# An eigensolver and a two-layer graph network: another leaf sweep on GpSimd, one relu moved to ScalarE, four normalizations placed earlier

## The chip, the cores and the metric

One core of one Trainium2 chip. The time is the device time of one execution in microseconds; the median of three executions is compared. Engines: TensorE (PE in the rows; PEld are its weight loads), VectorE (DVE), ScalarE (ACT), GpSimd (POOL) and SyncE (SP), which issues the transfers.

## The reference

`x` is 128 batches of 128 nodes with 128 features, `adj` a symmetric 128 x 128 matrix. All in float32.

```python
h = relu(layernorm(x));  x = x + L0(h, adj)
h = relu(layernorm(x));  x = x + L1(h, adj)

def L0(f, A):                       # spectral layer
    L_norm = d_inv_sqrt * (diag(deg) - A) * d_inv_sqrt
    _, U = eigh(L_norm)             # 128 x 128, the signs of the columns matter
    out = relu((U.T @ f) @ W1 + b1) @ W2 + b2
    return U @ out

def L1(x, adj):                     # graph convolution, then LSTMs over windows
    h = relu(adj @ (x @ Wg0 + bg0))
    h = relu(adj @ (h @ Wg1 + bg1))
    for p in 1..4:                  # windows of p nodes, LSTM of p steps,
        last = lstm_last(p, windows of h)    # its last state replaces
        h[:, p-1::p] = last                  # the last node of each window
    return h
```

## The kernel before, in words

**The eigenvectors.** VectorE and TensorE reduce the matrix to tridiagonal form in 127 Householder steps (`householder`). Two counts of sign changes (`sturm`) give the eigenvalues, a factorization from both ends (`twisted`) the eigenvectors, and three rounds of `REFINES` sharpen them; in each the correction is a product of TensorE with `UT` (in `mms` and `also`). What remains open is the sign of the columns, which must agree with the reference. For it the QR iteration of the first 16 x 16 block is followed.

**The leaf sweep.** After the 16th Householder step VectorE hands `d16` (16 diagonal entries) and `e16` (squares of the entries beside it), in one partition, to GpSimd with `leaf_ready`. GpSimd makes `QR_SWEEPS` = 16 sweeps over them, instruction by instruction in `tensor_tensor` (TT) and `tensor_scalar` (TS). `go` issues an instruction that counts up the semaphore `pool_q`; `op` issues one and waits for it, and so for all before it. Each sweep first sets small entries to 0, finds the live block and its shift `SIG` (lines 359 to 387); this part is shared by both kernels. Then the sweep itself follows (lines 393 to 439), which ends in new `d16` and `e16` and multiplies a sign into `PAR`. The last sweep stops after the shift. After it `leaf_sign` is raised (line 440).

**Who waits for it.** In the last round of `REFINES` TensorE's queue holds, in this order: the product with `diag3`, the wait for `leaf_sign`, the product that spreads `PAR` over the partitions (line 729, from `leaf`), and the product with `UT` (line 630). VectorE copies the parity (line 1369), uses it up to line 1377 and updates U (line 1379). The first layer's products need U. The first layernorm and its product with `W1` are done earlier, beside the eigenvectors, on ScalarE and TensorE.

**The first layer** runs over 8 rounds of 4 streams of 4 batches: a product with U, relu, `W2`, a product with UT, and the addition to X.

**The second layer** has 8 rounds too (`second_layer` on each engine); all engines go through the list `ORDER` of (slot, stream). The slots are LIN, ZED, CONV (the steps of the graph convolution), then 11 cells of `CELLS` (p, step j, first window, windows), then TURN. Streams 0 and 1 are one slot ahead of streams 2 and 3. Cells 0 and 1 belong to p = 1, 2 and 3 to p = 2, 4 to 6 to p = 3, 7 to 10 to p = 4; they are 256, 168 or 128 columns wide. In a cell TensorE makes the gates in PSUM, ScalarE takes sigmoid and tanh of them (`gates`: three gates, then the tanh of the cell before it in `ORDER`, then the last gate), VectorE multiplies (`cell`, `hidden`). The next cell of the stream needs the hidden state. With CONV VectorE puts the relu of the convolution from PSUM into `HS`, in the order of nodes by batches, so that entries next to each other in the source lie 16 bytes apart; TensorE waits for `H_ready` ahead of the stream's cell 0. ScalarE also normalizes X for the next round (`normalize`, line 549): one batch of a stream behind each of four cells, listed in `NORM_AT`.

Of the kernel before, what the change touches and what calls it, by code (L numbers as in the profile page):

```python
# [6 lines left out]
ALU = mybir.AluOpType  # L7
# [3 lines left out]
N = 128  # L11
# [13 lines left out]
GB = 4  # L25
# [32 lines left out]
def build(nc, t_in, out):  # L58
    with ExitStack() as ctx:
# [31 lines left out]
        leaf3 = sb("leaf3", [N, 17 * LEAF])  # L91
# [64 lines left out]
        NORM_AT = [c for c, (p, j, _, _) in enumerate(CELLS) if p > 2 and j][:GB]  # L156
# [49 lines left out]
        def S_(i):  # L206
# [13 lines left out]
        y16, tail, span2, span4, span8, gam, ne16, neg16, prod, ratio, gain = \  # L220
            (leaf3[LP, c * LEAF:(c + 1) * LEAF] for c in range(11))
        det, fresh, length, shrink, lift = (leaf3[LP, 11 * LEAF + c * (LEAF + 1):11 * LEAF + (c + 1) * (LEAF + 1)]
                                            for c in range(5))
# [80 lines left out]
        def _(pool):  # L304
# [38 lines left out]
            SQ, SE = pick[:, 1, 0:1], pick[:, 2, 0:1]  # L343
            go(TS(pick[:, 0, :], d16, 1.0 / LEAF, None, ALU.mult))
            go(TT(pick[:, 1, :], d16, d16, ALU.mult))
            op(TS(pick[:, 2, :], e16, 2.0 / LEAF, None, ALU.mult))
            for w in (8, 4, 2, 1):
                op(TT(pick[:, :, 0:w], pick[:, :, 0:w], pick[:, :, w:2 * w], ALU.add))
            go(TT(SIG, SIG, SIG, ALU.mult))
            op(TS(SQ, SQ, 1.0 / LEAF, SE, ALU.mult, ALU.add))  # L350
            op(TS(SIG, SIG, 1.0 / 64 - 1.0, SQ, ALU.mult, ALU.add))
            op(TS(SIG, SIG, 1e-12, None, ALU.add))
            op(TT(SQ, SIG, neg16[:, 0:1], ALU.pow))
            op(TT(SE, SQ, S(HALF), ALU.pow))
            go(TS(e16, e16, SQ, 1.0, ALU.mult, ALU.mult))
            op(TS(d16, d16, SE, 1.0, ALU.mult, ALU.mult))

            for k in range(QR_SWEEPS):
# [30 lines left out]
                if k == QR_SWEEPS - 1:  # L389
                    op(TT(am[:, 0:1], d16[:, 0:1], SIG, ALU.subtract))  # L390
                    op(TS(T0, am[:, 0:1], 0.0, -2.0, ALU.is_ge, ALU.mult))
                    break
                n_am = go(TS(am, d16, SIG, 1.0, ALU.subtract, ALU.mult))
                go(TT(det[:, 1:2], d16[:, 0:1], SIG, ALU.subtract))
                go(TT(span2[:, 1:LEAF], e16[:, 1:LEAF], e16[:, 0:LEAF - 1], ALU.mult))
                n_tail = go(TS(tail[:, 1:2], ne16[:, 0:1], 1.0, None, ALU.mult))
                pool.wait_ge(pool_q, n_am)
                n_par = go(TS(T0, am[:, 0:1], 0.0, -2.0, ALU.is_ge, ALU.mult))
                pool.wait_ge(pool_q, n_tail)
                for i in range(1, LEAF):  # L400
                    n_det = go(TS(det[:, i + 1:i + 2], det[:, i:i + 1], am[:, i:i + 1], tail[:, i:i + 1],  # L401
                                  ALU.mult, ALU.add))
                    if i < LEAF - 1:
                        n_tail = go(TT(tail[:, i + 1:i + 2], det[:, i:i + 1], ne16[:, i:i + 1], ALU.mult))
                    if i == 2:
                        go(TS(S(PAR), T0, 1.0, S(PAR), ALU.add, ALU.mult))
                    if i == 3:
                        go(TT(span4[:, 3:LEAF], span2[:, 3:LEAF], span2[:, 1:LEAF - 2], ALU.mult))
                    if i == 5:
                        go(TT(span8[:, 7:LEAF], span4[:, 7:LEAF], span4[:, 3:LEAF - 4], ALU.mult))  # L410
                    pool.wait_ge(pool_q, max(n_det, n_tail))

                n_len = go(TT(fresh[:, 1:], det[:, 1:], det[:, 1:], ALU.mult))
                go(TT(prod, det[:, 0:LEAF], det[:, 1:], ALU.mult))
                pool.wait_ge(pool_q, n_len)
                now = fresh
                for w, span in ((1, e16), (2, span2), (4, span4), (8, span8)):
                    n_lift = go(TT(lift[:, w:], now[:, 0:LEAF + 1 - w], span[:, w - 1:LEAF], ALU.mult))
                    if w == 1:
                        go(TS(length, fresh, TINY, None, ALU.add))  # L420
                        now = length
                        pool.wait_ge(pool_q, n_lift + 1)
                    else:
                        pool.wait_ge(pool_q, n_lift)
                    n_len = go(TT(length[:, w:], length[:, w:], lift[:, w:], ALU.add))
                    pool.wait_ge(pool_q, n_len)

                go(TT(shrink[:, 1:LEAF], length[:, 1:LEAF], neg16[:, 1:LEAF], ALU.pow))
                op(TT(ratio[:, 0:LEAF - 1], e16[:, 0:LEAF - 1], length[:, 0:LEAF - 1], ALU.mult))
                n_gam = go(TT(gam, prod, shrink[:, 0:LEAF], ALU.mult))  # L430
                n_ratio = go(TT(ratio[:, 0:LEAF - 1], ratio[:, 0:LEAF - 1], shrink[:, 1:LEAF], ALU.mult))
                n_gain = go(TT(gain[:, 0:LEAF - 1], length[:, 2:], shrink[:, 1:LEAF], ALU.mult))
                pool.wait_ge(pool_q, n_gam)
                n_shift = go(TT(d16[:, 0:LEAF - 1], d16[:, 1:LEAF], gam[:, 0:LEAF - 1], ALU.add))
                pool.wait_ge(pool_q, n_gain)
                go(TT(e16[:, 0:LEAF - 1], ratio[:, 0:LEAF - 1], gain[:, 0:LEAF - 1], ALU.mult))
                pool.wait_ge(pool_q, n_shift)
                go(TT(d16[:, 0:LEAF - 1], d16[:, 0:LEAF - 1], gam[:, 1:LEAF], ALU.subtract))
                op(TT(d16[:, LEAF - 1:LEAF], SIG, gam[:, LEAF - 1:LEAF], ALU.add))
# [6 lines left out]
        def _(act):  # L446
# [139 lines left out]
            def second_layer(it, more):  # L586
# [4 lines left out]
                for n, i in ORDER:  # L591
                    c = n - CELL
                    if n == LIN:
                        act.wait_ge(lin_kept[i], it + 1)
                        nc.scalar.activation(yS[i], linS[i], ACT.Relu).then_inc(y_ready[i], 1)
                    elif CELL <= n < TURN:
                        act.wait_ge(gates_ready[i], it * len(CELLS) + c + 1)
                        gates(it, c, i, (GATE_I, GATE_G, GATE_F))
                    if waiting:
                        cell_tanh(it, *waiting)  # L600
                        waiting = None
                    if CELL <= n < TURN:
                        gates(it, c, i, (GATE_O,))
                        waiting = (c, i)
                        if more and c in NORM_AT:
                            normalize(it + 1, i, NORM_AT.index(c), h1_ready)

# [259 lines left out]
        def _(dve):  # L867
# [616 lines left out]
            def second_layer(it, more, extra=None):  # L1484

                waiting = None
                for n, i in ORDER:
# [8 lines left out]
                    elif n == CONV:  # L1496
                        dve.wait_ge(conv_ready[i], it + 1)
                        V.tensor_scalar(nodes(HS[i]).rearrange("p n b -> p b n"), batches(bank[i][0]), 0.0, None,
                                        ALU.max).then_inc(H_ready[i], 1)
# [43 lines left out]
```

## Time and profile before

| | |
|---|---|
| median of 3 executions | 1431.33 us (1430.49 to 1431.35) |
| profiled execution | 1430.49 us, span 1428.8 us |
| mean granted clock of TensorE | 0.961 |
| busy TensorE / VectorE / ScalarE / GpSimd | 84% / 74% / 64% / 26% |
| GpSimd's last leaf instruction | 489.28 us |
| one round of the second layer | 94.5 us |

The busy shares are means over two halves that differ: in the first (the eigenvectors) the engines wait for each other instruction by instruction, in the second (the layers) TensorE has a long queue. Times of rows are microseconds from the start of the span unless they are marked ns. "Idle before" with an arrow names what an engine waited for.

### The profile page before, as it was taken

The numbers are of one execution on the slowest core, as the hardware profiler recorded it, in microseconds if no ns is written. First come the engines' busy times: TensorE is split into PE (matmuls) and PEld (weight loads), VectorE is DVE, ScalarE is ACT, GpSimd is POOL, SyncE is SP. The second block draws the span as 40 slices with busy tenths as digits, with TensorE's granted clock in tenths as the row PEclk, the third lists the DMA queues.
The fourth block names the chain that finished last, engine by engine and source line by source line (L and its number), as shares of the span: only waits on it lengthen the run. The fifth ranks groups of instructions, "written<-read, shape, count | busy, mean of one in ns | idle before, by whom it ended". The sixth has DMA issues, their size and how long they took to land.

```text
span 1428.8 us, 26235 instructions
## 1 busy us (share of the span) xinstructions
PE 1195.4 (84%) x7137; PEld 1074.1 (75%) x7137; DVE 1057.1 (74%) x5304; ACT 918.4 (64%) x3434; POOL 377.0 (26%) x1371
## 2 busy tenths in 40 slices
PE   5777777777706613999999999999999999999998
PEld 4666666666605512778898998998989989989897
DVE  8999999998999998677577456565564665655645
ACT  4677766666519910224795786867957768679576
POOL 0288888888888500000002000000000000000000
PEclk9999999999959965899999999999999999999999
DMA  9300000000000000231001000010010000100101
GB/s 271 98 2 1 2 1 2 1 2 2 1 0 1 2 0 1 59 89 31 1 1 30 0 15 15 0 29 0 0 29 0 15 15 0 29 0 0 30 1 31
DMA packets 43636, 28.85 MB, mean 20 GB/s; under 512 B 1520, under 2 KB 39440, under 8 KB 43536
## 3 DMA queue, kind: packets, MB, share of 16 engines
q1 hardware_dynamic: 43536, 27.81, 6.9%
q14 instruction: 73, 0.60, 0.1%
q8 instruction: 27, 0.44, 0.1%
HBM read 19.42 MB, written 8.39 MB: 19 GB/s over the span
## 4 chain that ended last, share of the span: by engine, by line
PE 62%; DVE 28%; ACT 3%; issue 2%; ACTq 0%; DVEq 0%
PE bank L837 14%; PE bank L827 10%; PE bank L832 8%; PE bank L840 8%; PE bank L638 4%; DVE PV L1155 3%; DVE PV L1225 2%; PE bank L757 2%; PE bank L809 2%; PE bank L643 2%; PE bank L801 2%; PE bank L765 2%; PE bank L795 2%; PE bank L772 2%; DVE RC L1219 2%
## 5 line engine op out<-in xcount | busy, mean ns | idle before, releaser
L576 ACT ACTIVATE BIG<-bank,bias 128x128 f32<-128x128 f32 (+2 forms) x544 | 226.7, 417 | 161.7 <-PE bank L840 102.2
L837 PE MATMUL bank<-spare,wT 128*128 128x256 f32 (+2 forms) x1408 | 311.2, 321 | 0.0
L576 ACT ACTIVATE PV<-bank,bias 128x256 f32<-128x256 f32 (+2 forms) x704 | 301.5, 431 | 0.0
L837 PEld LDWEIGHTS bank<-spare,wT 128*128 128x128 f32 x1408 | 234.8, 191 | 13.2
L827 PE MATMUL bank<-spare,wT 128*128 128x128 f32 (+2 forms) x1088 | 226.3, 319 | 4.1 <-DVE spare L1459 2.7
L1445 DVE TENSOR_TENSOR BIG<-BIG,PV 128x128 f32<-128x128 f32 (+2 forms) x192 | 62.9, 328 | 207.7 <-ACT BIG L576 207.7
L827 PEld LDWEIGHTS bank<-spare,wT 128*128 128x128 f32 x1088 | 169.5, 191 | 19.2 <-DVE spare L1459 6.1
L840 PE MATMUL bank<-spare,wT 128*128 128x128 f32 (+2 forms) x768 | 169.7, 303 | 0.0
L638 PE MATMUL bank<-ident 128*128 128x2 f32 x254 | 74.4, 363 | 85.2 <-DVE ident L983 84.1
L832 PE MATMUL bank<-spare,wT 128*128 128x128 f32 (+2 forms) x768 | 141.6, 307 | 3.7 <-DVE spare L1457 1.4
L638 PEld LDWEIGHTS bank<-ident 128*128 128x128 f32 x254 | 63.7, 311 | 96.2 <-DVE ident L983 94.8
L584 ACT ACTIVATE spare<-spare 128x256 f32<-128x256 f32 (+2 forms) x352 | 133.0, 378 | 4.2 <-DVE spare L1448 3.9
L840 PEld LDWEIGHTS bank<-spare,wT 128*128 128x128 f32 x768 | 125.2, 191 | 3.3
L1442 DVE TENSOR_TENSOR spare<-BIG,PV 128x256 f32<-128x256 f32 (+2 forms) x160 | 60.7, 379 | 86.3 <-ACT PV L576 86.2
L832 PEld LDWEIGHTS bank<-spare,wT 128*128 128x128 f32 x768 | 113.8, 191 | 14.1 <-DVE spare L1457 10.8
L465 ACT ACTIVATE sc<-bank 128x1 f32<-128x1 f32 x127 | 21.7, 171 | 109.9 <-PE bank L638 109.9
L643 PE MATMUL bank<-A,UC 128*128 128x127 f32 (+63 forms) x254 | 87.4, 441 | 4.1 <-DVE UC L948 1.2
L401 POOL TENSOR_SCALAR leaf<-leaf 1x1 f32<-1x1 f32 x225 | 82.5, 367 | 17.4
L640 PE MATMUL bank<-ident 128*128 128x126 f32 (+62 forms) x252 | 84.1, 431 | 0.0
L643 PEld LDWEIGHTS bank<-A,UC 128*128 128x128 f32 x254 | 63.5, 310 | 24.9 <-DVE UC L948 24.9
L442 POOL TENSOR_TENSOR ln<-ln,half 128x64 f32<-128x64 f32 x1 | 10.6, 10550 | 260.3 <-DVE ln L1062 260.3
L557 ACT ACTIVATE PV<-bank,b 128x512 f32<-128x512 f32 x32 | 22.0, 687 | 87.8 <-PE bank L757 87.8
(423 smaller groups left out, 2848.6 us busy)
## 6 DMA issues: line engine op xcount, KB each, us to landing
spare<-in_x SPq DMA_DIRECT2D x32, 256.0 KB, 3.7
out<-X SPq DMA_DIRECT2D x32, 256.0 KB, 2.4
spare<-in_L_gnn_Wih SPq DMA_DIRECT2D x4, 256.0 KB, 4.5
spare<-in_L_gnn_Whh SPq DMA_DIRECT2D x4, 256.0 KB, 4.0
W<-in_L_gnn_W SPq DMA_DIRECT2D x2, 64.0 KB, 2.9
Wg<-in_L_gnn_Wg SPq DMA_DIRECT2D x2, 64.0 KB, 2.4
adj<-in_adj SPq DMA_DIRECT2D x1, 64.0 KB, 1.8
X<-in_x SPq DMA_DIRECT2D x4, 0.5 KB, 17.0
```

Of the source, the lines that this page charges most:

```text
L401: n_det = go(TS(det[:, i + 1:i + 2], det[:, i:i + 1], am[:, i:i + 1], tail[:, i:i + 1], ALU.mult, ALU.add))
L576: last = nc.scalar.activation(gate_out[q][i][:, 0:T], gate(i, q, T), ACT.Tanh if q == GATE_G else ACT.Sigmoid, bias=bias[:, at:at + 1])
L584: nc.scalar.activation(tS[i][:, 0:T], cS[i][:, 0:T], ACT.Tanh).then_inc(tanh_ready[i], 1)
L638: nc.tensor.matmul(banks[7][:, 0:2], x_wide, ident[:, t:N + 1:N - t], start=True, stop=True).then_inc(s_ready, 1)
L640: nc.tensor.matmul(banks[0][:, t + 1:N], x_wide, ident[:, t + 1:N], start=True, stop=True).then_inc(xb_ready, 1)
L643: nc.tensor.matmul(banks[1][:, live(k)], u_c.to_broadcast([N, N]), A[:, live(k)], start=True, stop=True).then_inc(pb_ready, 1)
L827: last = nc.tensor.matmul(gate(i, q, T), wT[:, 0, p - 1, q * D:(q + 1) * D], xt, start=True, stop=(j == 0))
L832: last = nc.tensor.matmul(gate(i, q, T), wT[:, 1, p - 1, q * D:(q + 1) * D], hS[i][:, 0:T], start=False, stop=True)
L837: last = nc.tensor.matmul(gate(i, q, T), wT[:, 0, p - 1, q * D:(q + 1) * D], xt, start=True, stop=(j == 0))
L840: last = nc.tensor.matmul(gate(i, q, T), wT[:, 1, p - 1, q * D:(q + 1) * D], hS[i][:, 0:T], start=False, stop=True)
L1442: V.tensor_tensor(cS[i][:, 0:T], gI[i][:, 0:T], gG[i][:, 0:T], ALU.mult).then_inc(cell_ready[i], 1)
L1445: V.tensor_tensor(gI[i][:, 0:T], gI[i][:, 0:T], gG[i][:, 0:T], ALU.mult).then_inc(cell_part[i], 1)
```

## The change

Three edits. (1) In the leaf sweep the scaling of `d16` and `e16` ahead of the sweeps is gone, and the recurrence over the 16 entries is another one: before, `det` and `tail` are carried by multiply-adds and products, and one `pow` over the row divides at the end; after, each entry's pivot `am` is followed by its inverse `rho` (a `pow` with exponent -1 of one element), 15 times, with another set of row operations behind it. (2) In the second layer the relu of CONV moves from VectorE's queue to ScalarE's, as an activation with the same operands. (3) `NORM_AT` takes all cells with j > 0, no longer only those of p > 2; its first four are then cells 3, 5, 6, 8, where they were 5, 6, 8, 9.

```diff
--- before.py
+++ after.py
@@ -88,7 +88,7 @@
         BIG = sb("BIG", [N, 8 * GW])
         leaf = sb("leaf", [N, 8 * LEAF + 64])
         half = sb("half", [N, 1])
-        leaf3 = sb("leaf3", [N, 17 * LEAF])
+        leaf3 = sb("leaf3", [N, 10 * LEAF])
         leaf2 = sb("leaf2", [N, 7 * LEAF])
         U = sb("U", [N, N])
         UT = sb("UT", [N, N])
@@ -153,7 +153,7 @@
         TURN = CELL + len(CELLS)
         ORDER = [(LIN, i) for i in range(STREAMS)]             + [(n, i) for slot in range(ZED, TURN + 1) for pair, n in (((0, 1), slot), ((2, 3), slot - 1))
                for i in pair if n > LIN] + [(TURN + 1, i) for i in range(STREAMS)] + [(TURN, i) for i in (2, 3)]
-        NORM_AT = [c for c, (p, j, _, _) in enumerate(CELLS) if p > 2 and j][:GB]
+        NORM_AT = [c for c, (_, j, _, _) in enumerate(CELLS) if j][:GB]
         adj_in = sem("adj_in")
         consts = sem("consts")
         v_ = sem("v_")
@@ -217,10 +217,7 @@
         pick = leaf2[LP, 64:112].rearrange("p (c f) -> p c f", f=LEAF)
         sg = leaf[LP, 96:160]
 
-        y16, tail, span2, span4, span8, gam, ne16, neg16, prod, ratio, gain = \
-            (leaf3[LP, c * LEAF:(c + 1) * LEAF] for c in range(11))
-        det, fresh, length, shrink, lift = (leaf3[LP, 11 * LEAF + c * (LEAF + 1):11 * LEAF + (c + 1) * (LEAF + 1)]
-                                            for c in range(5))
+        rho, y16, we, we2, lift, ey, c16, gam, ne16, neg16 = (leaf3[LP, c * LEAF:(c + 1) * LEAF] for c in range(10))
         SIG, T0, R_ = (pick[:, c, 0:1] for c in range(3))
 
 
@@ -340,21 +337,6 @@
             def go(ins):
                 return q.did(ins)
 
-            SQ, SE = pick[:, 1, 0:1], pick[:, 2, 0:1]
-            go(TS(pick[:, 0, :], d16, 1.0 / LEAF, None, ALU.mult))
-            go(TT(pick[:, 1, :], d16, d16, ALU.mult))
-            op(TS(pick[:, 2, :], e16, 2.0 / LEAF, None, ALU.mult))
-            for w in (8, 4, 2, 1):
-                op(TT(pick[:, :, 0:w], pick[:, :, 0:w], pick[:, :, w:2 * w], ALU.add))
-            go(TT(SIG, SIG, SIG, ALU.mult))
-            op(TS(SQ, SQ, 1.0 / LEAF, SE, ALU.mult, ALU.add))
-            op(TS(SIG, SIG, 1.0 / 64 - 1.0, SQ, ALU.mult, ALU.add))
-            op(TS(SIG, SIG, 1e-12, None, ALU.add))
-            op(TT(SQ, SIG, neg16[:, 0:1], ALU.pow))
-            op(TT(SE, SQ, S(HALF), ALU.pow))
-            go(TS(e16, e16, SQ, 1.0, ALU.mult, ALU.mult))
-            op(TS(d16, d16, SE, 1.0, ALU.mult, ALU.mult))
-
             for k in range(QR_SWEEPS):
                 go(TT(y16[:, 0:15], d16[:, 0:15], d16[:, 1:16], ALU.mult))
                 op(TS(lift[:, 0:15], e16[:, 0:15], 1.0 / QR_EPS2, None, ALU.mult))
@@ -387,55 +369,46 @@
                 op(TT(SIG, SIG, S(OG), ALU.subtract))
 
                 if k == QR_SWEEPS - 1:
-                    op(TT(am[:, 0:1], d16[:, 0:1], SIG, ALU.subtract))
+                    op(TS(am[:, 0:1], d16[:, 0:1], SIG, 1e-15, ALU.subtract, ALU.add))
                     op(TS(T0, am[:, 0:1], 0.0, -2.0, ALU.is_ge, ALU.mult))
                     break
-                n_am = go(TS(am, d16, SIG, 1.0, ALU.subtract, ALU.mult))
-                go(TT(det[:, 1:2], d16[:, 0:1], SIG, ALU.subtract))
-                go(TT(span2[:, 1:LEAF], e16[:, 1:LEAF], e16[:, 0:LEAF - 1], ALU.mult))
-                n_tail = go(TS(tail[:, 1:2], ne16[:, 0:1], 1.0, None, ALU.mult))
-                pool.wait_ge(pool_q, n_am)
+                op(TS(am, d16, SIG, 1e-15, ALU.subtract, ALU.add))
+
                 n_par = go(TS(T0, am[:, 0:1], 0.0, -2.0, ALU.is_ge, ALU.mult))
-                pool.wait_ge(pool_q, n_tail)
-                for i in range(1, LEAF):
-                    n_det = go(TS(det[:, i + 1:i + 2], det[:, i:i + 1], am[:, i:i + 1], tail[:, i:i + 1],
-                                  ALU.mult, ALU.add))
-                    if i < LEAF - 1:
-                        n_tail = go(TT(tail[:, i + 1:i + 2], det[:, i:i + 1], ne16[:, i:i + 1], ALU.mult))
-                    if i == 2:
-                        go(TS(S(PAR), T0, 1.0, S(PAR), ALU.add, ALU.mult))
-                    if i == 3:
-                        go(TT(span4[:, 3:LEAF], span2[:, 3:LEAF], span2[:, 1:LEAF - 2], ALU.mult))
-                    if i == 5:
-                        go(TT(span8[:, 7:LEAF], span4[:, 7:LEAF], span4[:, 3:LEAF - 4], ALU.mult))
-                    pool.wait_ge(pool_q, max(n_det, n_tail))
-
-                n_len = go(TT(fresh[:, 1:], det[:, 1:], det[:, 1:], ALU.mult))
-                go(TT(prod, det[:, 0:LEAF], det[:, 1:], ALU.mult))
-                pool.wait_ge(pool_q, n_len)
-                now = fresh
-                for w, span in ((1, e16), (2, span2), (4, span4), (8, span8)):
-                    n_lift = go(TT(lift[:, w:], now[:, 0:LEAF + 1 - w], span[:, w - 1:LEAF], ALU.mult))
-                    if w == 1:
-                        go(TS(length, fresh, TINY, None, ALU.add))
-                        now = length
-                        pool.wait_ge(pool_q, n_lift + 1)
-                    else:
-                        pool.wait_ge(pool_q, n_lift)
-                    n_len = go(TT(length[:, w:], length[:, w:], lift[:, w:], ALU.add))
-                    pool.wait_ge(pool_q, n_len)
-
-                go(TT(shrink[:, 1:LEAF], length[:, 1:LEAF], neg16[:, 1:LEAF], ALU.pow))
-                op(TT(ratio[:, 0:LEAF - 1], e16[:, 0:LEAF - 1], length[:, 0:LEAF - 1], ALU.mult))
-                n_gam = go(TT(gam, prod, shrink[:, 0:LEAF], ALU.mult))
-                n_ratio = go(TT(ratio[:, 0:LEAF - 1], ratio[:, 0:LEAF - 1], shrink[:, 1:LEAF], ALU.mult))
-                n_gain = go(TT(gain[:, 0:LEAF - 1], length[:, 2:], shrink[:, 1:LEAF], ALU.mult))
+                n_rho = go(TT(rho[:, 0:1], am[:, 0:1], neg16[:, 0:1], ALU.pow))
+                pool.wait_ge(pool_q, n_par)
+                go(TS(S(PAR), T0, 1.0, S(PAR), ALU.add, ALU.mult))
+                pool.wait_ge(pool_q, n_rho)
+                for i in range(LEAF - 1):
+                    op(TS(am[:, i + 1:i + 2], rho[:, i:i + 1], ne16[:, i:i + 1], am[:, i + 1:i + 2],
+                          ALU.mult, ALU.add))
+                    op(TT(rho[:, i + 1:i + 2], am[:, i + 1:i + 2], neg16[:, 0:1], ALU.pow))
+
+                op(TT(y16, rho, rho, ALU.mult))
+                op(TT(we[:, 1:LEAF], y16[:, 1:LEAF], e16[:, 0:LEAF - 1], ALU.mult))
+                now, then = we, we2
+                for w in (1, 2, 4, 8):
+                    n_lift = go(TT(lift[:, w:LEAF], now[:, w:LEAF], y16[:, 0:LEAF - w], ALU.mult))
+                    if w < 8:
+                        go(TT(then[:, w:LEAF], now[:, w:LEAF], now[:, 0:LEAF - w], ALU.mult))
+                        now, then = then, now
+                    pool.wait_ge(pool_q, n_lift)
+                    op(TT(y16[:, w:LEAF], y16[:, w:LEAF], lift[:, w:LEAF], ALU.add))
+
+                op(TT(ey[:, 0:LEAF], e16, y16, ALU.mult))
+                op(TS(c16[:, 1:LEAF], ey[:, 0:LEAF - 1], 1.0, None, ALU.add))
+                op(TT(c16[:, 1:LEAF], c16[:, 1:LEAF], neg16[:, 1:LEAF], ALU.pow))
+                n_gam = go(TT(gam, c16, am, ALU.mult))
+                go(TT(ey[:, 0:LEAF - 1], ey[:, 0:LEAF - 1], c16[:, 1:LEAF], ALU.mult))
                 pool.wait_ge(pool_q, n_gam)
+                n_lift = go(TT(lift, gam, am, ALU.mult))
                 n_shift = go(TT(d16[:, 0:LEAF - 1], d16[:, 1:LEAF], gam[:, 0:LEAF - 1], ALU.add))
-                pool.wait_ge(pool_q, n_gain)
-                go(TT(e16[:, 0:LEAF - 1], ratio[:, 0:LEAF - 1], gain[:, 0:LEAF - 1], ALU.mult))
+                pool.wait_ge(pool_q, n_lift)
+                n_lift = go(TT(lift, lift, e16, ALU.add))
                 pool.wait_ge(pool_q, n_shift)
                 go(TT(d16[:, 0:LEAF - 1], d16[:, 0:LEAF - 1], gam[:, 1:LEAF], ALU.subtract))
+                pool.wait_ge(pool_q, n_lift)
+                go(TT(e16[:, 0:LEAF - 1], ey[:, 0:LEAF - 1], lift[:, 1:LEAF], ALU.mult))
                 op(TT(d16[:, LEAF - 1:LEAF], SIG, gam[:, LEAF - 1:LEAF], ALU.add))
             TS(S(PAR), T0, 1.0, S(PAR), ALU.add, ALU.mult).then_inc(leaf_sign, 1)
             pool.wait_ge(ln_var, 3)
@@ -593,6 +566,10 @@
                     if n == LIN:
                         act.wait_ge(lin_kept[i], it + 1)
                         nc.scalar.activation(yS[i], linS[i], ACT.Relu).then_inc(y_ready[i], 1)
+                    elif n == CONV:
+                        act.wait_ge(conv_ready[i], it + 1)
+                        nc.scalar.activation(nodes(HS[i]).rearrange("p n b -> p b n"), batches(bank[i][0]),
+                                             ACT.Relu).then_inc(H_ready[i], 1)
                     elif CELL <= n < TURN:
                         act.wait_ge(gates_ready[i], it * len(CELLS) + c + 1)
                         gates(it, c, i, (GATE_I, GATE_G, GATE_F))
@@ -1493,10 +1470,6 @@
                         dve.wait_ge(z_ready[i], it + 1)
                         V.tensor_tensor(batches(zS[i]), batches(bank[i][3]),
                                         bg1B[:].unsqueeze(1).to_broadcast([N, GB, D]), ALU.add).then_inc(z_kept[i], 1)
-                    elif n == CONV:
-                        dve.wait_ge(conv_ready[i], it + 1)
-                        V.tensor_scalar(nodes(HS[i]).rearrange("p n b -> p b n"), batches(bank[i][0]), 0.0, None,
-                                        ALU.max).then_inc(H_ready[i], 1)
                     elif CELL <= n < TURN:
                         cell(it, n - CELL, i)
                     elif n == TURN:
```

## Rows read from the trace of the kernel before

**Rows 1.** The page: busy time by engine, and GpSimd in 40 slices.

```profile
PE 1195.4 (84%) x7137; PEld 1074.1 (75%) x7137; DVE 1057.1 (74%) x5304; ACT 918.4 (64%) x3434; POOL 377.0 (26%) x1371
...
POOL 0288888888888500000002000000000000000000
```

**Rows 2.** GpSimd grouped by line, whole span: busy us, mean ns of one, idle before.

```profile
L401 POOL TENSOR_SCALAR leaf<-leaf 1x1 f32<-1x1 f32 x225 | 82.5, 367 | 17.4
L428 POOL TENSOR_TENSOR leaf<-leaf 1x15 f32<-1x15 f32 x15 | 41.8, 2787 | 1.2
...
L425 POOL TENSOR_TENSOR leaf<-leaf 1x16 f32<-1x16 f32 (+3 forms) x60 | 13.1, 219 | 4.8
...
L385 POOL TENSOR_TENSOR leaf<-leaf 1x1 f32<-1x1 f32 x16 | 8.9, 559 | 1.3
```

**Rows 3.** Timeline of GpSimd: start us, duration us, line, operation, operands.

```profile
62.04 0.10 POOL L337 MEMSET leaf<- 1x16 f32 x1
...
442.56 0.33 POOL L401 TENSOR_SCALAR leaf<-leaf 1x1 f32<-1x1 f32 x1
...
449.25 0.21 POOL L431 TENSOR_TENSOR leaf<-leaf 1x15 f32<-1x15 f32 x1
449.43 0.21 POOL L432 TENSOR_TENSOR leaf<-leaf 1x15 f32<-1x15 f32 x1
...
458.26 0.54 POOL L385 TENSOR_TENSOR leaf<-leaf 1x1 f32<-1x1 f32 x1
458.88 0.18 POOL L386 TENSOR_TENSOR leaf<-leaf 1x1 f32<-1x1 f32 x1
...
489.28 0.26 POOL L440 TENSOR_SCALAR leaf<-leaf 1x1 f32<-1x1 f32 x1
```

**Rows 4.** Lines 359 and 387: duration ns min/median/max, first and last start us.

```profile
L359 POOL TENSOR_TENSOR leaf<-leaf x16: 203/203/672, 67.6 to 479.6; 1x15 f32<-1x15 f32 x16
...
L387 POOL TENSOR_TENSOR leaf<-leaf x16: 179/179/459, 76.4 to 488.4; 1x1 f32<-1x1 f32 x16
```

**Rows 5.** Timeline of all engines where the sign is used.

```profile
572.99 0.58 PE L729 MATMUL bank<-leaf,ones 1*128 1x1 f32 x2
...
574.47 0.79 PE L630 MATMUL bank<-m,UT 128*128 128x128 f32 x2 [0.90 <-DVE m L1348]
574.54 0.15 DVE L1369 COPY sc<-bank 128x1 f32<-128x1 f32 x1
...
575.63 0.29 DVE L1379 TENSOR_TENSOR U<-U,bank 128x128 f32<-128x128 f32 x1
```

**Rows 6.** Timelines of VectorE and GpSimd beside each other, at two places.

```profile
145.19 2.80 POOL L428 TENSOR_TENSOR leaf<-leaf 1x15 f32<-1x15 f32 x1
...
145.27 0.30 DVE L986 SCALAR_TENSOR_TENSOR A<-uB,sc,A 128x82 f32<-128x82 f32 x1
...
428.92 2.29 DVE L1136 TENSOR_TENSOR PV<-dB,XG 128x2048 f32<-128x2048 f32 x1
429.25 2.12 POOL L383 TENSOR_SCALAR leaf<-leaf 1x1 f32<-1x1 f32 x1
```

**Rows 7.** A round: us, busy PE, PEld, DVE, ACT, POOL, PEclk, DMA share, GB/s.

```profile
858.90:953.40 94.50, 93.57 (x626) 86.29 (x625) 54.48 (x158) 69.94 (x221) 0.00 (x0) 1.00 0.04 11
```

**Rows 8.** The same round: groups by line and form, then the timeline.

```profile
L549 ACT ACTIVATE ahead<-X,ln 128x128 f32 x16 | 8.1, 505 | 0.0
...
L1498 DVE TENSOR_SCALAR spare<-bank 128x512 f32<-128x512 f32 x4 | 4.2, 1082 | 0.4 <-PE bank L809 0.4
...
L595 ACT ACTIVATE PV<-PV 128x512 f32<-128x512 f32 x4 | 2.5, 630 | 4.4 <-DVE PV L1490 4.4
...
872.97 0.43 DVE L1459 TENSOR_TENSOR spare<-PV,spare 128x256 f32<-128x256 f32 x1
...
873.60 0.59 PE L827 MATMUL bank<-spare,wT 128*128 128x256 f32 x2
873.80 0.47 ACT L576 ACTIVATE BIG<-bank,bias 128x256 f32<-128x256 f32 x1 [1.47 <-PE bank L837]
```

## Prediction

> **What bounds the kernel now.** I read the page first: which engine is busy, and in which of the 40 slices. TensorE is busy for 84% of the span, VectorE 74%, ScalarE 64%, and GpSimd for only 26%, all of it in one stretch from slice 1 to slice 13 [rows 1]. The kernel has two halves. Up to the last update of U at 575.63 [rows 5] an eigendecomposition is made, in which VectorE runs one long chain; behind it come the first and second layer, in which TensorE does nearly everything. GpSimd's stretch is the leaf iteration `QR_SWEEPS`, which works beside VectorE and hands over one number, the sign `PAR`, through `leaf_sign`. Nobody waits for it now. The reader's first question must be how long that stays so, since most of the diff lies there.
>
> Then the timeline of GpSimd, which gives the stretch itself: its constants are set at 62.04, the first sweep starts at 67.6 [rows 4], the last instruction before the sign at 489.28 (0.26 long, so 489.5) [rows 3]. Next the timeline around the place where the sign is used: TensorE spreads it with the product at 572.99. The product after it in TensorE's queue is at 574.47 (for it TensorE waits on VectorE's line 1348), VectorE copies the parity at 574.54 and has its use of it done before the update of U at 575.63 [rows 5]. If the sign comes at T, the product starts some 0.1 later (an estimate, the 0.08 of GpSimd's own waits below), takes 0.58, and VectorE needs another 1.1 from the copy to the update (575.63 - 574.54): T + 1.8. The update is on time when T is at most 573.8. **Cover: 573.8 - 489.5 = 84.3 us.**
>
> Last the second layer by rounds. In one of the eight rounds, 94.5 us long, TensorE is busy for 93.57, ScalarE for 69.94, VectorE for 54.48 [rows 7]. So this half is TensorE's, with small stalls.
>
> **Part 1, the leaf sweep: the old cost.** First and last start of line 359 are 67.6 and 479.6, 15 sweeps apart: 27.46 us each. From line 359 to line 387 it is 8.8 us in the first and in the last sweep [rows 4]; with the step of line 387 itself 9.1. That part stays. What is replaced took 27.46 - 9.1 = 18.4 us in each of 15 sweeps. Ahead of the sweeps, the scaling of `d16` and `e16` is removed: from the constants' end to the first sweep, 62.2 to 67.6, 5.4 us.
>
> **The new cost.** Prices of steps. An instruction that waits for the one before starts 0.08 us after that one's end (458.26 + 0.54, next at 458.88); one that doesn't wait follows 0.18 after the other's start when both are short rows (449.25, 449.43) [rows 3]. With the means of the groups [rows 2]: a scalar multiply-add of one element with two operands from memory (the form of line 401) 0.367 + 0.08 = 0.45; a `pow` of one element (line 385) 0.559 + 0.08 = 0.64; a `pow` of 15 elements (line 428) 2.787 + 0.08 = 2.87; a row operation (line 425) 0.219 + 0.08 = 0.30. A row with scalars I price as the multiply-add, 0.45. These means hold what VectorE's traffic costs GpSimd.
>
> - Head: `am` 0.45, the parity factor 0.2, the first `pow` 0.56, the product into `PAR` 0.2: 1.4.
> - The loop over i: 15 pairs of multiply-add and `pow`, each waiting for the other: 15 x (0.45 + 0.64) = 16.3. The old loop had the multiply-add on the path too, but no `pow`; its second chain (`tail`) cost a short multiply.
> - `y16` and `we`: 0.6. Four doublings: three of 0.18 + 0.18 + 0.30 and one of 0.6: 2.6.
> - `ey` 0.3, the sum in `c16` 0.4, the `pow` of 15 elements 2.87: 3.6. That one is there in both kernels.
> - Tail: seven steps of 0.18 and a last one of 0.3: 1.6.
>
> Sum 26.1, where 18.4 was. New sweep 9.1 + 26.1 = 35.2 us, 7.7 more. Fifteen make 115 us more, less 5.4: 110 us against a cover of 84.3. In places: 62.2 + 15 x 35.2 = 590, then the last short sweep: 9.1, two steps of 0.32 and 0.26, so 600. **T = 600, and the update of U comes 600 - 573.8 = 26 us later.** While GpSimd works on, TensorE stands at the wait for `leaf_sign`, the product with `UT` is queued behind it, VectorE waits for that product, and then U, UT and all 32 groups wait. No other work fills that gap: the first layer needs U. What VectorE does before 573.8 has now 26 us to spare, so a little slowing by GpSimd there is free.
>
> The bound of this term: the pair is the uncertain price. With the shorter rows of the timeline, 0.33 + 0.08 (442.56) and 0.62 (458.26), the pair [rows 3] is 1.03 in place of 1.09, the sweep 34.3, T 587 (13 us). With 10% on top of all the new part 37.8, T 639 is the far end (65); GpSimd loses most where VectorE runs its largest operations, as at 429.25, where an instruction took 2.12 [rows 6]; how it fares beside VectorE after 489.5 no row shows, so I put the likely upper end at 615.
>
> **Part 2, the relu of `CONV`, from VectorE to ScalarE.** Four in a round. On VectorE one takes 1082 ns; ScalarE's plain relu of as many elements takes 630 [rows 8]. The output is written with a stride of 16 bytes, and no ScalarE row shows that; bounds 0.63 and 1.08. The Trainium skill (SBUF — State Buffer, section SBUF: two separate sides) says that each access which crosses to a new 16-byte line pays; by that the upper bound would hold for ScalarE as well. For streams 0 and 1 ScalarE is idle (it waits for the first gates). For streams 2 and 3 the relus fall between the last gate of cell 0 and the first of cell 1, ahead of which ScalarE is idle for 1.47 us [rows 8]. Two at 0.63 fit: nothing. Two at 1.08 overrun by 0.5 to 0.7, and the tanh of stream 1, behind the relu of stream 2, makes VectorE's product of stream 1 some 0.4 late (I count it from ScalarE's queue: the gate, the relu, the tanh); it ends at 873.40 now, and TensorE wants it at 873.60 [rows 8]: 0.2 to spare, so some 0.25 a round. I take the upper bound, the row of the same access: 8 x 0.25 = 2. VectorE's 4.3 us a round go free, but it is idle 40 us in a round [rows 7], so they win nothing beyond the small stalls.
>
> **Part 3, `NORM_AT`.** The list of cells was 5, 6, 8, 9 and becomes 3, 5, 6, 8: one normalization for each stream moves from cell 9 to cell 3. It takes 505 ns [rows 8]. At cell 9 it was hidden behind gates that ScalarE had to wait for; at cell 3 it is hidden for streams 0, 2 and 3 in the same way (TensorE needs longer for a wide cell), and for stream 1 it lies ahead of the gates and tanh that cell 4 waits for, up to 0.4 later, with something like the 0.2 to spare of part 2: 0.1 to 0.2 a round, 7 rounds, about 1. If nothing is to spare, 3. The least is 0.
>
> **Sum.** 26 + 2 + 1 = 29. The profiled execution took 1430.49 (span 1428.8 and 1.7 around it), the median of three is 1431.33; I add to the median: **1460 us**.
>
> **The rivals.**
>
> *The sign still comes in time.* One mechanism: the pair of multiply-add and `pow` is short enough. It decides at a sweep of (573.8 - 62.2 - 10) / 15 = 33.4 us, that is a pair of 0.97 in place of 1.09. For it speaks only that a multiply-add can be as short as 0.41; against it that the `pow` alone takes 0.56 by sixteen executions. Then the end is not later than before but for parts 2 and 3: 1429 to 1434, not slower. Chance 6%; faster by over 0.2% (about 2.9 us, which is what a measurement of this kernel can tell) only if besides that the small stalls of the second layer go: 2 to 3%.
>
> *A `pow` shuts VectorE out.* GpSimd and VectorE hinder each other: beside line 1136 (2.29 us) a GpSimd instruction of one element took 2.12 [rows 6], where its like of line 401 takes 0.37 [rows 2]. If a `pow` held VectorE up in turn, 15 more of 0.56 in each 35 us would stretch VectorE's chain, which runs for 512 us beside GpSimd (62 to 573.8), by up to 24%; with half of its instructions concerned 61 us, end about 1495. Against it: inside the `pow` of 2.80 us at 145.19 VectorE's line 986 with two operands from memory started and took its usual 0.30 [rows 6]. The Trainium skill (SBUF — State Buffer, Who interferes with whom) has the shared pair of ports held for the whole instruction and the other engine fully blocked; by that this rival would come about, and the trace contradicts it for the `pow`. Chance 4%.
>
> *The sweeps are longer than their parts.* Beside VectorE's work after 489.5 GpSimd may stall more than the means of its lines hold: T 615 to 635, time 1475 to 1495. For it: the 2.12 of the last rival. Against: the means already hold stalls of that kind. Chance 12%.
>
> *The second layer turns ScalarE-bound.* If the moved relus and normalizations push ScalarE over TensorE in the narrow cells, each round loses 1 to 2 us: 1468 to 1476. For: ScalarE is 74% busy in a round and would be at 77 to 79%. Chance 8%.
>
> My forecast, sign late by 13 to 41 us, 70%.
>
> **Range and chances.** Forecast alone: 1446 to 1476. To leave out no more than 2 in 10 I reach up into the third and fourth rival: 1444 to 1482. Slower 0.92, within 0.2% 0.05, faster 0.03.
>
> **What would show it.** On GpSimd: 15 `pow` of one element in each sweep of about 0.56, starts of the sweep's first line 35.2 apart, the last instruction near 600. On TensorE: one idle stretch of some 25 us ahead of the sign's product, released by GpSimd. Up to there VectorE's times unchanged within 2 us; in the rounds of the second layer 94.5 to 95 us, the relu on ScalarE between 0.63 and 1.08. I am wrong if GpSimd ends before 574, if Householder steps grow, or if a round grows by more than 1 us.

## The result, and the profile after

| | before | after |
|---|---|---|
| median | 1430.91 us (4 executions) | 1474.04 us (1473.32 to 1474.99, 4 executions) |
| ratio | | 1.0303 (95% interval 1.0285 to 1.0321) |
| span of the profiled execution | 1428.8 us | 1471.7 us |
| last leaf instruction starts | 489.28 us | 613.98 us |
| update of U (line 1379 / 1356) | 575.63 us | 616.01 us |

The change makes the kernel 43 us slower. The forecast was 1460, with a range of 1444 to 1482. In the spans the difference is 42.9, and it has two parts: up to the update of U 616.01 - 575.63 = 40.4, from there to the end (1471.7 - 616.01) - (1428.8 - 575.63) = 2.5. One execution of a kernel below, the one with the list of `NORM_AT` alone, ran in a slow state (1652.16 us, mean granted clock 0.787); it is left out of that kernel's median, and as it was the traced one, nothing is read from that kernel's trace.

The page after, for [rows 1]: GpSimd's stretch reaches three slices further, into slice 16 (slices counted from 0, as in the prediction). VectorE's share is lower because the span is longer and because its 32 relus are gone (1028.3 us busy for 1057.1).

```profile
PE 1196.4 (81%) x7137; PEld 1072.5 (73%) x7137; DVE 1028.3 (70%) x5272; ACT 948.9 (64%) x3466; POOL 476.5 (32%) x1371
...
POOL 0288888888888888500002000000000000000000
```

The chain that ended last, by engine, before and after. GpSimd, which had no part in it, holds a third:

```profile
PE 62%; DVE 28%; ACT 3%; issue 2%; ACTq 0%; DVEq 0%
```

```profile
PE 52%; POOL 32%; issue 6%; DVE 3%; ACT 2%; ACTq 0%; DVEq 0%; POOLq 0%
```

The place where the sign is used, for [rows 5] (timeline; in brackets the idle time before and who ended it). TensorE stands for 42.49 us at the product of the sign. Behind it all goes as forecast: 616.01 is 1.8 after 614.24, the end of GpSimd's last instruction.

```profile
613.98 0.26 POOL L413 TENSOR_SCALAR leaf<-leaf 1x1 f32<-1x1 f32 x1
...
614.29 0.58 PE L706 MATMUL bank<-leaf,ones 1*128 1x1 f32 x2 [42.49 <-POOL leaf L413]
...
614.80 0.80 PE L607 MATMUL bank<-m,UT 128*128 128x128 f32 x2
614.90 0.16 DVE L1346 COPY sc<-bank 128x1 f32<-128x1 f32 x1 [40.71 <-PE bank L706]
...
616.01 0.29 DVE L1356 TENSOR_TENSOR U<-U,bank 128x128 f32<-128x128 f32 x1
```

GpSimd by line (busy us, mean ns of one), for [rows 2]: 15 `pow` of one element in each sweep (line 385), the multiply-add between them (383), the `pow` of 15 elements (400). These prices are within 4% of the lines of before (559, 367 and 2787).

```profile
L385 POOL TENSOR_TENSOR leaf<-leaf 1x1 f32<-1x1 f32 x225 | 123.6, 549 | 18.7
L383 POOL TENSOR_SCALAR leaf<-leaf 1x1 f32<-1x1 f32 x225 | 85.5, 380 | 21.9
L400 POOL TENSOR_TENSOR leaf<-leaf 1x15 f32<-1x15 f32 x15 | 41.7, 2778 | 1.2
```

The first line of the sweep, for [rows 4] (first and last start):

```profile
L341 POOL TENSOR_TENSOR leaf<-leaf x16: 202/204/248, 62.1 to 604.5; 1x15 f32<-1x15 f32 x16
```

And three of its starts from the timeline:

```profile
529.02 0.21 POOL L341 TENSOR_TENSOR leaf<-leaf 1x15 f32<-1x15 f32 x1
...
570.02 0.20 POOL L341 TENSOR_TENSOR leaf<-leaf 1x15 f32<-1x15 f32 x1
...
604.47 0.20 POOL L341 TENSOR_TENSOR leaf<-leaf 1x15 f32<-1x15 f32 x1
```

The mean is (604.47 - 62.12) / 15 = 36.2 us a sweep. They are not alike: the one from 529 takes 41.0, the next, in nearly all of which VectorE stands still, 34.45. The two engines side by side at 545 show why:

```profile
545.23 0.74 DVE L1238 TENSOR_TENSOR BIG<-BIG 128x256 f32<-128x256 f32 x2
545.45 1.86 POOL L383 TENSOR_SCALAR leaf<-leaf 1x1 f32<-1x1 f32 x1
545.88 0.76 DVE L1241 TENSOR_TENSOR V<-BIG 128x256 f32<-128x256 f32 x2
...
547.39 0.54 POOL L385 TENSOR_TENSOR leaf<-leaf 1x1 f32<-1x1 f32 x1
```

A multiply-add of one element, else 0.33, waits 1.5 us longer while VectorE runs operations with two operands from memory back to back. Summed over the whole timeline of GpSimd, what instructions took above the median of their line and form, where that is over 0.2 us, is 12.8 us: 7.5 of it at 378 to 381, 418 to 431 and 467 to 474, and 5.3 at 536 to 551. In the kernel before the same sum is 8.3 us, all of it before 476.

In the other direction nothing is seen. The x update of the last of VectorE's 127 Householder steps starts at 369.8 before and 369.2 after (last number of the starts), beside 134 of the added `pow`:

```profile
L983 DVE SCALAR_TENSOR_TENSOR ident<-sc x127: 209/219/264, 14.5 to 369.8; 128x1 f32<-128x1 f32 x127
```

```profile
L960 DVE SCALAR_TENSOR_TENSOR ident<-sc x127: 209/219/264, 14.5 to 369.2; 128x1 f32<-128x1 f32 x127
```

VectorE's last step that does without the sign comes no later either, after 210 of the added `pow` (the kernel before, then after):

```profile
574.34 0.28 DVE L1367 COPY m<-bank 128x128 f32<-128x128 f32 x1
```

```profile
573.91 0.28 DVE L1344 COPY m<-bank 128x128 f32<-128x128 f32 x1
```

The second layer: a round of it after, in the columns of [rows 7], and under it the moved relu with its durations (min/median/max). ScalarE has 3.4 us more, VectorE 4.0 less, TensorE's work is the same. From the timeline the first product of LIN comes 94.45 us apart before (953.23 to 1331.05 in four rounds) and 94.88 after (994.26 to 1373.79): 0.43 a round.

```profile
903.50:998.00 94.50, 93.57 (x623) 85.84 (x622) 50.48 (x153) 73.34 (x226) 0.00 (x0) 1.00 0.04 11
```

```profile
L571 ACT ACTIVATE spare<-bank x32: 1094/1107/1167, 714.5 to 1388.1; 128x512 f32<-128x512 f32 x32
```

In that round the timeline gives the place (to be read against [rows 8]). Behind the last gate of cell 0 of stream 1 (912.15) comes the relu of stream 2 (912.51), then the tanh of stream 1 (913.37), then VectorE's product (913.85), and TensorE loads the weights for the next cell of stream 1 only when that is through (914.33). The order in the queue is the one that the prediction counted.

```profile
912.15 0.47 ACT L549 ACTIVATE PV<-bank,bias 128x256 f32<-128x256 f32 x1
...
912.51 1.10 ACT L571 ACTIVATE spare<-bank 128x512 f32<-128x512 f32 x1
...
913.37 0.45 ACT L557 ACTIVATE spare<-spare 128x256 f32<-128x256 f32 x1
913.69 1.11 ACT L571 ACTIVATE spare<-bank 128x512 f32<-128x512 f32 x1
913.85 0.43 DVE L1436 TENSOR_TENSOR spare<-PV,spare 128x256 f32<-128x256 f32 x1 [1.10 <-ACT spare L557]
914.33 0.30 PEld L804 LDWEIGHTS bank<-spare,wT 128*128 128x128 f32 x2 [0.37 <-DVE spare L1436]
914.33 0.70 PE L804 MATMUL bank<-spare,wT 128*128 128x256 f32 x2
```

The kernel before had the same relu of stream 2 ahead of the same product, but in VectorE's own queue; the product started at 872.97 [rows 8], 1.42 after the last gate:

```profile
871.55 0.47 ACT L576 ACTIVATE PV<-bank,bias 128x256 f32<-128x256 f32 x1
...
871.91 0.42 ACT L584 ACTIVATE spare<-spare 128x256 f32<-128x256 f32 x1
872.07 1.07 DVE L1498 TENSOR_SCALAR spare<-bank 128x512 f32<-128x512 f32 x1
```

There the tanh ran beside the relu. On ScalarE it comes behind it, so both lie on the way to the product: 1.70 after the gate (912.15 to 913.85), 0.28 later.

### The profile page after: what moved, and what is told of

It reads as the page before. It is cut to its first block, busy times and chain, and to the rows that moved or that the text cites. A ratio compares the mean times of both kernels' runs of the same rounds, so it can differ in the third digit from the quotient of the medians.

```text
span 1471.7 us, 26235 instructions
## 1 busy us (share of the span) xinstructions
PE 1196.4 (81%) x7137; PEld 1072.5 (73%) x7137; DVE 1028.3 (70%) x5272; ACT 948.9 (64%) x3466; POOL 476.5 (32%) x1371
## 4 chain that ended last, share of the span: by engine, by line
PE 52%; POOL 32%; issue 6%; DVE 3%; ACT 2%; ACTq 0%; DVEq 0%; POOLq 0%
PE bank L814 13%; PE bank L804 10%; POOL leaf L385 9%; PE bank L809 8%; PE bank L817 7%; POOL leaf L383 6%; POOL leaf L400 3%; PE bank L734 2%; PE bank L786 2%; PE bank L778 2%; PE bank L742 2%; PE bank L772 2%; PE bank L749 2%; PE bank L757 2%; ACT BIG L549 1%
## 5 line engine op out<-in xcount | busy, mean ns | idle before, releaser
L549 ACT ACTIVATE PV<-bank,bias 128x256 f32<-128x256 f32 (+2 forms) x704 | 304.8, 436 | 0.0
L385 POOL TENSOR_TENSOR leaf<-leaf 1x1 f32<-1x1 f32 x225 | 123.6, 549 | 18.7
L383 POOL TENSOR_SCALAR leaf<-leaf 1x1 f32<-1x1 f32 x225 | 85.5, 380 | 21.9
```

The lines of the kernel that those rows point to most:

```text
L383: op(TS(am[:, i + 1:i + 2], rho[:, i:i + 1], ne16[:, i:i + 1], am[:, i + 1:i + 2], ALU.mult, ALU.add))
L385: op(TT(rho[:, i + 1:i + 2], am[:, i + 1:i + 2], neg16[:, 0:1], ALU.pow))
L549: last = nc.scalar.activation(gate_out[q][i][:, 0:T], gate(i, q, T), ACT.Tanh if q == GATE_G else ACT.Sigmoid, bias=bias[:, at:at + 1])
```

## The experiments

Eleven kernels, each beside runs of the kernel before on the same chip.

**The parts one by one.** First the new leaf sweep alone: of the diff all edits but those of CONV and `NORM_AT`.

> The kernel before with the new leaf sweep alone. Theory (the late sign makes nearly all of the 43 us): 40.4 us more than before, about 1471.5; TensorE idle for 42 to 43 us ahead of the sign's product; the rounds of the second layer 94.45 us as before. Rival (the second layer pays more than the traces show, by ScalarE's queue): 1455 or less here, the rest in the run with the two other edits.

Measured: 1471.59 against 1430.94, ratio 1.0286 (1.027 to 1.0302), 40.7 us. TensorE waits for the sign as in the changed kernel:

```profile
PE bank L702 <- POOL leaf L413: 41.7, 1, 41.7
```

Then the two other edits together, with the old leaf sweep:

> The kernel before with the relu of CONV on ScalarE and the new list of NORM_AT, the old leaf sweep. Theory: 7 rounds grow by 0.43 us each as in the changed kernel, 1433.5 to 1434, and the sign is not waited for. Rival (the two edits cost nothing and the 2.5 us come from the late start): 1431.

Measured: 1433.66 against 1430.94, ratio 1.0020 (1.0011 to 1.0029): 2.7 us. 40.7 + 2.7 = 43.4, and the whole is 43.1: the parts add up, and no cost of the late start by itself is left over.

The relu alone:

```diff
     elif n == CONV:                       # ScalarE's queue
+        act.wait_ge(conv_ready[i], it + 1)
+        nc.scalar.activation(nodes(HS[i]).rearrange("p n b -> p b n"), batches(bank[i][0]),
+                             ACT.Relu).then_inc(H_ready[i], 1)
```

> The kernel before with the relu of CONV on ScalarE alone. Theory (the relu's 1.1 us on ScalarE delays the tanh of stream 1 ahead of cell 1): a round grows by 0.25 to 0.43, the kernel by 2 to 3.3 us: 1433.5. Rival (the normalization at cell 3 is the cost): 1431, no change.

Measured: 1433.19 against 1431.05, ratio 1.0015 (1.0006 to 1.0024): 2.1 us, 0.27 a round. And the list alone, `if j` for `if p > 2 and j`:

> The kernel before with the new list of NORM_AT alone. Theory: 0 to 0.15 us a round, 1431 to 1432. Rival: 0.3 to 0.4 a round, 1434.

Measured: 1432.22 against 1431.05, ratio 1.0008 (0.9999 to 1.0017). 1.2 us, not clear of zero; the range of the theory holds it, the rival's 3 us not.

**Where the cover ends.** The changed kernel with fewer sweeps (`QR_SWEEPS = 15`, then 14); the output's signs may differ.

> The changed kernel with 15 leaf sweeps in place of 16 (the sign may come out otherwise; all other work is the same). Theory (a cover with an edge near 573.8): the sign comes a quiet sweep of 34.45 earlier, at 579.8, 6 us late: 1439.5, GpSimd still on the path. Rival (any work on GpSimd costs in proportion, by its traffic beside VectorE): 43/16, so 2.7 us less than the changed kernel, 1471.

Measured: 1440.47 (1440.06 to 1443.21), ratio 1.0066 (1.005 to 1.0081). The profiled execution is the slowest of them; in it the last instruction starts at 583.1, and TensorE waits for 10.6 us.

> The changed kernel with 14 leaf sweeps. Theory: the sign is there at about 545, before it is wanted; the time is that of the two other edits alone, 1434, and the second removed sweep brings 6 us only in place of 34. Rival (proportion): 1468.6.

Measured: 1433.99, ratio 1.0021 (1.0012 to 1.0030), and nobody waits for the sign. Ahead of each: the last leaf instruction's start, with 15 and with 14 sweeps.

```profile
L413 POOL TENSOR_SCALAR leaf<-leaf x1: 258/258/258, 583.1 to 583.1; 1x1 f32<-1x1 f32 x1
```

```profile
L413 POOL TENSOR_SCALAR leaf<-leaf x1: 257/257/257, 541.1 to 541.1; 1x1 f32<-1x1 f32 x1
```

The first sweep taken away is worth 33.6 us, the second 6.5: one edge, no proportion.

**The pow in the loop.**

```diff
-op(TT(rho[:, i + 1:i + 2], am[:, i + 1:i + 2], neg16[:, 0:1], ALU.pow))
+op(TT(rho[:, i + 1:i + 2], am[:, i + 1:i + 2], neg16[:, 0:1], ALU.mult))
```

> The changed kernel with a product in place of the one-element pow in the loop (rho is then no inverse and the sweeps follow other numbers; instructions and waits are the same). Theory (the 15 pow in the chain are what carries the sweep past the cover): a pair falls from 1.08 to 0.45 + 0.27 = 0.72, the sweep by 5.4 to some 30.8, the sign at about 533: in time, 1434. Rival (the other new row operations are to blame too): still on the path, over 1440.

Measured: 1433.66, ratio 1.0023 (1.0014 to 1.0033). The sweeps start 30.2 us apart ((515.6 - 62.2) / 15), the last instruction at 525.4:

```profile
L341 POOL TENSOR_TENSOR leaf<-leaf x16: 202/204/252, 62.2 to 515.6; 1x15 f32<-1x15 f32 x16
```

So without the 15 `pow` the sign comes in time, and the other new operations fit: they leave the sweep at 30.2 where the old one took 27.5. The `pow` add the other 5.9 (36.16 - 30.23). Whether they alone, on the old sweep, would have passed the cover was not tried. An estimate from these numbers is 27.5 + 5.9 = 33.4 for such a sweep, which is just the edge that the prediction worked out. Both parts together made the sign 40 us late.

**What lengthens the sweeps.** Both kernels add work to VectorE in `sturm`, ahead of the 40.7 us for which it waits for the sign. The first issues line 1114, `PV3 = dB - XG`, three times:

```diff
+for _ in range(2):
+    op(V.tensor_tensor(PV3, dB..., XG..., ALU.subtract))
 op(V.tensor_tensor(PV3, dB..., XG..., ALU.subtract))
```

> The changed kernel, in which VectorE's largest operation with two operands from memory (128x2048, 2.3 us, twice in the kernel) is issued three times in place of once; VectorE has 42 us to spare there. Theory (GpSimd stands while such an operation runs): four more stalls of up to 2.2 us, the sign 6 to 9 us later, 1480 to 1483. Rival (GpSimd is only slowed by VectorE's general load, or not at all): within 1 us of 1474.

Measured: 1483.03, 9.0 us more than the changed kernel (the kernel before took 1431.05 beside this run and 1430.91 beside the changed one). The last leaf instruction starts at 623.87, 9.9 later. Three GpSimd instructions of one row, else 0.2, take as long as VectorE's three operations, and each ends with one of them:

```profile
379.30 4.63 DVE L1114 TENSOR_TENSOR PV<-dB,XG 128x2048 f32<-128x2048 f32 x2
383.96 2.29 DVE L1116 TENSOR_TENSOR PV<-dB,XG 128x2048 f32<-128x2048 f32 x1
...
379.42 2.25 POOL L405 TENSOR_TENSOR leaf<-leaf 1x15 f32<-1x15 f32 x1
381.64 2.36 POOL L407 TENSOR_TENSOR leaf<-leaf 1x16 f32<-1x16 f32 x1
383.96 2.36 POOL L409 TENSOR_TENSOR leaf<-leaf 1x15 f32<-1x15 f32 x1
```

The second adds reductions, which read one operand:

```diff
 op(V.tensor_tensor(PV3, dB..., XG..., ALU.subtract))
+for _ in range(2):
+    op(V.tensor_reduce(act_dummy[:], pivots, AX_X, ALU.add))
```

> The changed kernel with four added reductions over the same 128x2048 elements, which read one operand from memory; some 2.2 us each on VectorE. Theory (only operations with two operands from memory shut GpSimd out): no stall, 1474 within 1 us. Rival (any long operation of VectorE does): 6 to 9 us more, as in the run with two operands.

Measured: 1476.80, 2.8 us more than the changed kernel: neither the theory's "within 1 us" nor the rival's 6 to 9. The last leaf instruction starts at 616.51, 2.5 later. Beside the added reductions GpSimd runs at its usual pace:

```profile
379.44 2.28 DVE L1114 TENSOR_TENSOR PV<-dB,XG 128x2048 f32<-128x2048 f32 x1
381.76 4.61 DVE L1117 TENSOR_REDUCE act_dummy<-PV 128x1 f32<-128x2048 f32 x2
...
379.64 2.15 POOL L342 TENSOR_TENSOR leaf<-leaf 1x15 f32<-1x15 f32 x1
381.78 0.28 POOL L343 TENSOR_SCALAR leaf<-leaf 1x15 f32<-1x15 f32 x1
```

The reductions differ in a second way: they write next to nothing. In the changed kernel VectorE also has a long operation of one operand that writes a full row, and there too GpSimd keeps its pace:

```profile
572.70 0.94 DVE L1324 RECIPROCAL m<-m 128x128 f32<-128x128 f32 x1
572.99 0.21 POOL L351 TENSOR_TENSOR leaf<-leaf 1x15 f32<-1x15 f32 x1
```

But one operand is no pass by itself. From 472.41 to 474.13 VectorE runs eight `tensor_scalar` operations of 0.34 back to back, each with one row and one scalar for each partition, and a `pow` of GpSimd, else 0.54, takes 1.65 beside them:

```profile
472.41 0.34 DVE L1184 TENSOR_SCALAR PV<-D,lam 128x128 f32<-128x128 f32 x1
472.50 1.65 POOL L385 TENSOR_TENSOR leaf<-leaf 1x1 f32<-1x1 f32 x1
```

So these runs show the stall beside operations of two row operands, and none beside reductions; that only the number of operands decides, as the theory had it, they do not show.

The sums of GpSimd's long instructions, made as above, are 12.8 us in the changed kernel, 21.8 with the operations of two operands and 15.5 with the reductions. The differences, 9.0 and 2.7, lie close to the measured 9.0 and 2.8. None of the long instructions of the last run falls in an added reduction. The 2.7 us come from VectorE's later operations, which meet other instructions of GpSimd when all of VectorE is shifted by the reductions. Most of it is one meeting, with a line of two operands; in the changed kernel GpSimd's largest excess beside the same line (1152 there) is 0.21:

```profile
427.76 3.76 DVE L1155 SCALAR_TENSOR_TENSOR BIG<-iota_f,cnt,BIG 128x128 f32<-128x128 f32 x14
...
429.16 2.49 POOL L381 TENSOR_SCALAR leaf<-leaf 1x1 f32<-1x1 f32 x1
```

That the shift causes it is argued from where the instructions lie, not tried by itself.

**What the relu's length and place cost.**

```diff
-nc.scalar.activation(nodes(HS[i]).rearrange("p n b -> p b n"), batches(bank[i][0]), ACT.Relu)
+nc.scalar.activation(HS[i], bank[i][0], ACT.Relu)
```

> The kernel before with the relu of CONV on ScalarE, written side by side in place of 16 bytes apart (the entries land in another order, so the windows hold other numbers). Theory (the stride makes the 1.107 us, and its length the 0.3 us a round): the relu takes 0.63 to 0.7, the time is that of the kernel before, 1431. Rival (the place in ScalarE's queue costs, whatever the length): 1433, as with the stride.

Measured: 1430.34 against 1430.26, ratio 1.000 (0.9991 to 1.0009). The relu takes 600 ns:

```profile
L598 ACT ACTIVATE spare<-bank x32: 597/600/612, 674.5 to 1344.8; 128x512 f32<-128x512 f32 x32
```

> The kernel before with the relu of CONV on ScalarE for streams 0 and 1 only. Theory (ScalarE is idle there, the cost comes from streams 2 and 3): 1431, same as before. Rival (any moved relu costs its share): 1432.

Measured: 1430.53 against 1430.26, ratio 1.0003 (0.9994 to 1.0012). The interval reaches 1.7 us, so by the time alone the rival's 1 us is not excluded. The traces are clearer. How long TensorE's weight loads waited for VectorE's product, from 715 to 1375 (sum in us, times, longest), in the kernel before, with all four relus moved, and third with the short relu; with only those of streams 0 and 1 moved the line reads as the third:

```profile
PEld bank L827 <- DVE spare L1459: 4.9, 7, 0.7
```

```profile
PEld bank L831 <- DVE spare L1463: 7.4, 14, 0.7
```

```profile
PEld bank L831 <- DVE spare L1463: 4.9, 7, 0.7
```

The seven new waits, one a round and 2.5 us in all, are there only with all four strided relus. So the 2.1 us need both: the 1.1 us that the stride makes of the relu, and the relus of streams 2 and 3, of which the first lies ahead of stream 1's tanh. Those two alone were not tried. No kernel here beats the one before.

## Why the prediction was right or wrong

- **The sign becomes the bound: right.** 84.3 us of cover, one wait of TensorE, released by GpSimd, nothing else to fill it. The two runs with fewer sweeps show the edge; the run with a product for the `pow` shows that the rest of the new sweep would have stayed within it.
- **The prices of the steps: right for a sweep without long stalls.** 0.64 for the `pow` and 0.45 for the multiply-add were forecast, 1.09 for the pair; the last loop, with VectorE idle, has 0.64 and 0.41, and the mean of all 225 pairs is 1.12. The median sweep took 35.1, where 35.2 was forecast. T + 1.8 for the update of U: 616.01.
- **The sweep as a sum of means: the mis-sized term.** Forecast 35.2, measured 36.16; 15 times the difference is 14.3, the whole miss of the sign (614.2 against 600), and with it of the time (43.1 against 29). By the terms of the sum, as means of the 15 sweeps: the common part 9.25 for 9.1, the head 1.8 for 1.4, the loop 16.7 for 16.3, the rest 8.35 for 8.4. By place: eleven sweeps took 34.5 to 35.7, four took 38.0, 39.9, 37.3 and 41.0, and these are 15.4 above the forecast together. "These means hold what VectorE's traffic costs GpSimd" was the step that failed. A stall of 1 to 2 us beside a large operation of VectorE can fall on any line of the sweep, and the common part, the head and the tail were priced from rows that had hardly met one.
- **The third rival ("longer than their parts", 12%): its size, in part its place.** It forecast T 615 to 635 by VectorE's work after 489.5; T was 614.2, just below. But by 494 the sweeps were 9.5 us behind the forecast already, and only 4.8 came after, by the sweep from 529. The first three long sweeps (from 343, 417 and 457) run beside operations of VectorE that the kernel before meets too: its own sweeps from 364 on took 29.3, 27.7, 29.3 and 29.1, after 26.7. So the trace of before could have priced most of the miss. The forecast has the mechanism right and is a third too small in its size.
- **A `pow` shuts VectorE out: did not happen.** Householder steps end at 369.2 where they ended at 369.8, and VectorE's last step ahead of the sign is at 573.91 where it was at 574.34. The row of VectorE at 145.27 had said so [rows 6]. What the Trainium skill says (SBUF — State Buffer, Who interferes with whom), that the loser is blocked for the whole instruction, the trace agrees with for VectorE's operations of two operands (2.25 to 2.36 of GpSimd beside 2.29). It also says that an operation with at most one input from memory leaves GpSimd alone, outside the modes in which VectorE uses both of its ports; the trace agrees for the reductions and the reciprocal. Which mode the `tensor_scalar` operations from 472.41 ran in, it does not tell. For GpSimd's `pow` the trace does not agree with the first: VectorE's operation of two operands started 0.08 us after a `pow` of 2.80 and took its usual 0.30.
- **The relu on ScalarE: right, in size too.** Forecast 0.25 a round and 2 us by the upper bound of its length; measured 1107 ns, 0.27 and 2.1 us. Some of that is luck: the product was to be 0.4 late with 0.2 to spare, and in the round shown it is 0.28 late. The rule of the Trainium skill cited beside it (SBUF — State Buffer, section SBUF: two separate sides), that an access which crosses into another 16-byte line pays, agrees with the rows: 1107 with the stride, 600 without.
- **`NORM_AT`: 1 us forecast, 1.2 measured,** within the noise of zero.
- **VectorE's freed time wins nothing: right.** Its 4 us a round were not on TensorE's path.

## What to carry to other kernels

Work that runs hidden beside a chain has a budget: read from the trace when its result is wanted, and price a change of it against that edge, not against its share of busy time. A serial recurrence of one-element instructions pays for each of them in full; a slow function belongs at its end, once for the row, as in the old sweep (2.78 us for 15 at once, 15 x 0.64 = 9.6 one behind the other). And a sum of quiet prices lacks the rare long stalls: when hidden GpSimd work gets longer, add the stalls phase by phase, by the instructions of VectorE that lie there, in the phases that it met before as well as in the new ones.

## What the runs showed of the hardware

- GpSimd's instructions stand while VectorE runs an operation with two operands from memory: instructions of 0.2 us took 2.25 to 2.36 beside operations of 2.29, three in a row. Beside reductions of 2.3 us with one operand they took their usual 0.21 to 0.28, and beside a reciprocal of 0.94, which has one operand and writes a full row, 0.21. Beside eight `tensor_scalar` operations of 0.34 with one row operand each, a `pow` of 0.54 took 1.65.
- In the other direction a `pow` of 2.8 us of GpSimd didn't hold up VectorE's operations with two operands (0.30 at 145.27), and 134 more `pow` of 0.55 left the Householder stage as it was (369.2 for 369.8).
- A `pow` of one element takes 549 ns, one of 15 elements 2778: 185 ns for each in the row, as a mean.
- ScalarE's relu of 128x512 from PSUM takes 600 ns with entries side by side and 1107 with 16 bytes between them; VectorE's took 1082 with that stride.
